# The last two layers of a four-layer transformer: attention outputs packed, turned and divided on VectorE, rope's partner by a shuffle, new orders

**Profile.** How to read it: one execution, slowest core, us unless ns; L and a number is a source line. 1 busy time by engine, 2 the same in 40 slices (tenths; PEclk the granted TensorE clock), 3 DMA queues, 4 the chain that set the end, 5 groups by cost and what they waited for, 6 DMA issues and landing times.

```text
span 1579.5 us, 40430 instructions
## 1 busy us (share of the span) xinstructions
PE 1131.4 (72%) x17244; PEld 844.7 (53%) x17244; DVE 839.6 (53%) x2474; ACT 544.0 (34%) x919; POOL 455.1 (29%) x553
## 2 busy tenths in 40 slices
PE   4899849937763942675778877788878867662992
PEld 2677639936553731433455554555555554442892
DVE  5587636647873112355538375574837565532333
ACT  2233112215421311413264643535363533350440
POOL 1123313327663003231222314132321303021451
PEclk9999969978875975786889889988998988775996
DMA  9920036633001113223232331322332210202574
GB/s 353 394 102 17 22 108 184 191 98 119 14 21 60 54 44 54 32 39 42 34 43 45 44 45 31 43 50 43 51 42 45 36 20 16 35 12 86 169 231 136
DMA packets 84253, 126.38 MB, mean 80 GB/s; under 512 B 14788, under 2 KB 61254, under 8 KB 83846
## 3 DMA queue, kind: packets, MB, share of 16 engines
q1 hardware_dynamic: 76136, 107.65, 27.6%
q0 software_dynamic: 6784, 14.04, 2.7%
q10 hardware_dynamic: 1152, 2.10, 0.4%
HBM read 53.61 MB, written 44.17 MB: 62 GB/s over the span
## 4 chain that ended last, share of the span: by engine, by line
PE 22%; DVE 16%; SPq 9%; DMA 7%; issue 4%; ACT 4%; POOL 2%; POOLq 1%; another core or an unknown queue 0%; DVEq 0%; ACTq 0%
SPq L1949 8%; DVE mx L1500 7%; DMA K<-spm 5%; PE ps L711 2%; PE ps L697 2%; PE ps L906 2%; PE ps L897 1%; PE ps L967 1%; PE ps L898 1%; PE ps L820 1%; DVE X L1031 1%; DVE bst L1003 1%; DVE mx L1491 1%; PE ps L581 1%; PE ps L883 1%
## 5 line engine op out<-in xcount | busy, mean ns | idle before, releaser
L1500 DVE TENSOR_REDUCE mx<-ps 128x2 f32<-128x1024 f32 (+3 forms) x176 | 189.3, 1121 | 104.7 <-PE ps L939 104.5
L1722 ACT ACTIVATE MW<-ps 128x1024 f32<-128x1024 f32 x160 | 154.7, 1029 | 78.3 <-PE ps L952 77.9
L1846 POOL DMA_INDIRECT xs<-xr,sidu x96 | 95.7, 997 | 138.4 <-DVE sidu L1161 99.1
L1868 POOL DMA_INDIRECT ys<-qf,toku x84 | 80.7, 960 | 151.2 <-DVE toku L1322 137.8
L967 PE MATMUL ps<-MW,Vp 128*16 128x128 f32 x2560 | 96.2, 296 | 3.9 <-ACT MW L1722 3.7
L529 PE MATMUL ps<-W,xr 128*128 128x128 f32 x192 | 38.9, 339 | 83.3 <-DVE xr L1016 52.6
L939 PE MATMUL ps<-K,Q 55*128 55x128 bf16 x512 | 51.1, 257 | 66.1 <-DMA K<-spm 66.1
L1789 POOL TENSOR_SCALAR rst<-bmv 128x4 f32<-128x4 f32 x64 | 15.6, 243 | 278.4 <-DVE bmv L1006 273.4
L711 PE MATMUL ps<-tmpA,MW 128*128 128x256 f32 x336 | 93.3, 394 | 3.5 <-DVE tmpA L1295 3.2
L1714 ACT ACTIVATE MW<-ps 128x1024 f32<-128x1024 f32 x64 | 62.7, 1027 | 90.2 <-PE ps L868 89.3
L697 PE MATMUL ps<-MW 128*128 128x128 f32 x672 | 82.0, 275 | 2.3 <-DVE qf L1310 1.5
(11 more groups left out here) (319 smaller groups left out, 2613.7 us busy)
## 6 DMA issues: line engine op xcount, KB each, us to landing
xs<-hb SPq DMA_DIRECT2D x66, 384.0 KB
MW<-l_moe_dram SPq DMA_DIRECT2D x19, 768.0 KB
MW<-l_moe_dram SPq DMA_DIRECT2D x23, 578.0 KB
Q<-spl SPq DMA_DIRECT2D x96, 64.0 KB
K<-spl SPq DMA_DIRECT2D x96, 64.0 KB
Q<-spm SPq DMA_DIRECT2D x96, 64.0 KB
K<-spm SPq DMA_DIRECT2D x96, 64.0 KB
tmpA<-xs SPq DMA_DIRECT2D x42, 132.0 KB
```

The lines of the kernel that those rows point to most:

```text
L1500: V.tensor_reduce(out=mx[1][:, :, s0:s0 + ns, t], in_=p.rearrange("p (e n) -> p e n", e=2)[:, :, 0:ns * nk].rearrange("p e (s k) -> p e s ...
L1722: A.activation(P3[k % 2][:, 1024 * half:1024 * half + 1024], p, ACT.Exp).then_inc(drained[u], 1)
L1846: G.indirect_dma_start(out=xs[L], out_offset=bass.IndirectOffsetOnAxis(ap=sidu[:, 4 * b + t:4 * b + t + 1], axis=0), in_=src[:, t, 0:128 i ...
L1868: G.indirect_dma_start(out=ys[L], out_offset=bass.IndirectOffsetOnAxis(ap=toku[:, s % 2, v:v + 1], axis=0), in_=ysb[s % 2][:, v, :], in_of ...
```

**Old kernel.**

| | us |
|---|---|
| time before, median of 3 runs | 1579.08 (1566.02 to 1582.93) |
| the profiled execution's own time | 1581.24 |
| its span | 1579.5 |
| TensorE (PE) busy in the span | 1131.4 (72%) |
| weight loads (PEld) busy | 844.7 (53%) |
| DVE busy | 839.6 (53%) |
| ACT busy | 544.0 (34%) |
| POOL busy | 455.1 (29%) |

**Computes.**

```python
# layer 2: attention in a window of 32 tokens to each side, 16 heads of 8
scores = jnp.einsum('bhqd,bhkd->bhqk', Q, K) / SCALE
attn = softmax(where(mask, scores, -inf)); out = jnp.einsum('bhqk,bhkd->bhqd', attn, V) ; y = out @ W_o.T
h = silu(x @ wg.T) * (x @ wu.T); y = h @ wd.T                  # ffn, hidden 384
# layer 3: rope, then attention over all pages of 32 keys up to the query's own
q = x @ wq; lat = x @ w_down; k = lat @ wk_up; v = lat @ wv_up
out[2i] = x1*c - x2*s; out[2i+1] = x1*s + x2*c                 # rope on q and k
attn = softmax(where(allowed, q.k * scale, min)); y = (attn @ v) @ wo
# then a mixture of 8 experts, one for each token
```

**Modification.**

- The products with V are packed: the V tile holds nine columns for each head between zeros (`v_cols`, 32 columns wide), heads h and h+8 add into the same 32 rows of PSUM, and a bank holds 256 columns where it held 512.
- DVE turns the 128x256 result in blocks of 32x32 straight from PSUM, divides in SBUF, and turns it back into `oT`. The ACT copies, both sorts of TensorE transposes (`_t`, `_u`) and their ring units are gone. `_j` does two products for each tile of 128 tokens, with weights spread to the packed rows (`_heads`), where it did one.
- Rope's partner came from a second matmul with swapped weights; now DVE shuffles partitions of the product with sine before POOL adds it.
- SyncE loads the constant rows of K and Q before the last barrier of layer 1's experts, one barrier is taken out on every engine, and DVE clears the V tiles with two more memsets.
- All places of the steps and the gap are new.

```diff
-SWAP = np.array([(2 * s + e) * HD + (d ^ 1) for e in range(2) for d in range(HD) for s in range(8)])
+PARTNER = [i ^ 8 for i in range(32)]
...
-    ("l2a_n", dict(PE=151.7, DVE=82.44, ACT=165.54)),
-    ("l2_p2", dict(ACT=184.74, POOL=160.76, SP=0)),
-    ("l2_m0", dict(PE=197.75, DVE=197.29)),
-    ("l2_m3", dict(PE=215.64, DVE=212.46)),
-    ("l2_n2", dict(PE=222.93, DVE=217.83, SP=36.73)),
-    ("l2_e0", dict(PE=235.35, ACT=242.26)),
-    ("l2_t0", dict(PE=254.91, DVE=245.08)),
-    ("l2_t3", dict(PE=259.89, DVE=251)),
-    ("l2_u", dict(PE=262.74, ACT=260.44)),
-    ("l2_j", dict(PE=263.02, DVE=259.98)),
-    ("l2f_n", dict(PE=270.43, DVE=263.51, ACT=267.1)),
-    ("l2f_o", dict(PE=272.57, DVE=272.36)),
-    ("l3a_n", dict(PE=276.53, DVE=276.73, ACT=277.51)),
-    ("l3_k", dict(PE=277.81, DVE=277.75, POOL=277.33)),
-    ("l3_p2", dict(ACT=296.47, POOL=281.42, SP=102.74)),
-    ("l3_m0", dict(PE=307.3, DVE=297.35)),
-    ("l3_m17", dict(PE=336.84, DVE=330.16)),
-    ("l3_m21", dict(PE=345.32, DVE=339.92)),
-    ("l3_n2", dict(PE=346.28, DVE=345.08, SP=156.24)),
-    ("l3_t0", dict(PE=363.33, DVE=358.88)),
-    ("l3_t3", dict(PE=408.37, DVE=399.77)),
-    ("l3_j", dict(PE=415.4, DVE=412.56)),
+    ("l2a_n", dict(PE=74.05, DVE=66.75, ACT=78.19)),
+    ("l2_p2", dict(ACT=130.89, POOL=120.59, SP=125.64)),
+    ("l2_m0", dict(PE=156, DVE=153.03)),
+    ("l2_m3", dict(PE=159.32, DVE=159.56)),
+    ("l2_n2", dict(PE=175.63, DVE=171.34, SP=171.4)),
+    ("l2_e0", dict(PE=185.27, ACT=188.15)),
+    ("l2_t0", dict(DVE=183.89)),
+    ("l2_t3", dict(DVE=203.84)),
+    ("l2_j", dict(PE=211.72, DVE=205.85)),
+    ("l2f_n", dict(PE=217.93, DVE=213.55, ACT=213.63)),
+    ("l2f_o", dict(PE=229.76, DVE=226.78)),
+    ("l3a_n", dict(PE=234.29, DVE=233.37, ACT=234.7)),
+    ("l3_k", dict(PE=239.02, DVE=236.07, POOL=240.02)),
+    ("l3_p2", dict(ACT=248.08, POOL=264.93, SP=249.92)),
+    ("l3_m0", dict(PE=265.54, DVE=258.63)),
+    ("l3_m17", dict(PE=290.99, DVE=279.37)),
+    ("l3_m21", dict(PE=300.99, DVE=298.81)),
+    ("l3_n2", dict(PE=304.64, DVE=300.02, SP=282.62)),
+    ("l3_t0", dict(DVE=319.27)),
+    ("l3_t3", dict(DVE=379.96)),
+    ("l3_j", dict(PE=388.36, DVE=385.39)),
-ORDER2 = lanes(STEPS2, 74.5)
+ORDER2 = lanes(STEPS2, 85.9)
...
-        opb = [[tmpA[:, 1024 * l + 512 * k:1024 * l + 512 * k + 512].rearrange("p (g q) -> p g q", g=4) for k in range(2)] for l in range(2)]
-        tcs = [tco[:, 2 * l, :, :] for l in range(2)]
-        ots = [tco[:, 2 * l + 1, :, :] for l in range(2)]
+        tT = [tmpA[:, 256 * z:256 * z + 256] for z in range(4)]
+        oT = [tco[:, 2 * l:2 * l + 2, :, :].rearrange("p a t d -> p (a t d)") for l in range(2)]
+
+        def free_dims(v, *ap):
+            return bass.AP(tensor=v.tensor, offset=v.offset, ap=[list(v.ap[0])] + [list(x) for x in ap])
+
+        def v_cols(l, chunk, h):
+
+            at = 232 * chunk + 27 * (h % 8) + 9 * (h // 8)
+            return vflat[l][:, at:at + 32]
+
+        def v_put(l, chunk):
+            return free_dims(vflat[l][:, 232 * chunk:232 * chunk + 8], (18, 2), (27, 8), (1, 8))
+
+        def pv_out(l, h, at, n):
+            j, g = h % 4, h % 8 // 4
+            return ps[32 * j:32 * j + 32, 6 + l, 128 * g + at:128 * g + at + n]
...
-            def out_u(key, l):
-                u, n, p = unit(key)
-                for t in range(4):
-                    tkey = (f"{key[0][:2]}_t{t}", key[1])
-                    e.wait_ge(drained_of(tkey), after(tkey))
+                wo = w(key[0][:2] + "_wo")
+                e.wait_ge(o_on[l], 4 * key[1] + 4)
                 e.wait_ge(drained[u], n)
                 for t in range(4):
-                    m = PE.transpose(p[:, 128 * t:128 * t + 128], tcs[l][:, t, :], ident)
-                m.then_inc(filled[u], 1)
-
-            def out_j(key, l):
-                u, n, p = unit(key)
-                ukey = (key[0][:2] + "_u", key[1])
-                e.wait_ge(drained_of(ukey), after(ukey))
-                e.wait_ge(drained[u], n)
-                for t in range(4):
-                    m = PE.matmul(p[:, 128 * t:128 * t + 128], ots[l][:, t, :], w(key[0][:2] + "_wo"), start=True, stop=True)
+                    for g in range(2):
+                        m = PE.matmul(p[:, 128 * t:128 * t + 128], oT[l][:, 256 * t + 128 * g:256 * t + 128 * g + 128], wo[:, 128 * g:128 * g + 128],
+                                      start=(g == 0), stop=(g == 1))
...
-            barrier()
...
-                    w0, w1 = ("l2_q", "l2_k") if name == "l2_q" else ("l3_q", "l3_qs")
-                    PE.matmul(p[:, 0:512], w(w0), xt, start=True, stop=True)
-                    PE.matmul(p[:, 512:1024], w(w1), xt, start=True, stop=True).then_inc(filled[u], 1)
+                    PE.matmul(p[:, 0:512], w("l2_q"), xt, start=True, stop=True)
+                    PE.matmul(p[:, 512:1024], w("l2_k"), xt, start=True, stop=True).then_inc(filled[u], 1)
+                elif name == "l3_q":
+                    u, n, p = unit((name, b))
+                    e.wait_ge(drained[u], n)
+                    PE.matmul(p[:, 0:512], w("l3_q"), xt_of("l3a_n", b), start=True, stop=True).then_inc(filled[u], 1)
...
-                            g, j = h // 4, h % 4
-                            at = 128 * g + 64 * c
                             o = col(h)[0] + 256 * c + 64 * col(h)[1]
-                            m = PE.matmul(ps[32 * j:32 * j + 16, 6, at:at + 64], Vp[0][:, 2 * t + c, h, :], P2[t % 2][:, o:o + 64],
-                                          start=True, stop=True, tile_position=(0, 32 * j), skip_group_check=True)
+                            m = PE.matmul(pv_out(0, h, 64 * c, 64), v_cols(0, 2 * t + c, h), P2[t % 2][:, o:o + 64],
+                                          start=(c == 0 and h < 4), stop=(h >= 8), tile_position=(0, 32 * (h % 4)), skip_group_check=True)
                     m.then_inc(pvd[0], 1)
-                elif name[:4] in ("l2_t", "l3_t"):
-                    out_t((name, b), int(name[1]) - 2, int(name[4]))
-                elif name in ("l2_u", "l3_u"):
-                    out_u((name, b), int(name[1]) - 2)
...
-                    PE.matmul(p[:, 0:512], w("l3_k")[0:64, :], lat, start=True, stop=True)
-                    PE.matmul(p[:, 512:1024], w("l3_ks")[0:64, :], lat, start=True, stop=True).then_inc(filled[u], 1)
+                    PE.matmul(p[:, 0:512], w("l3_k")[0:64, :], lat, start=True, stop=True).then_inc(filled[u], 1)
...
-                        g, j = h // 4, h % 4
-                        m = PE.matmul(ps[32 * j:32 * j + 16, 7, 128 * g:128 * g + 128], Vp[1][:, 4 * i + kt, h, :],
-                                      P3[k % 2][:, col(h)[0] + 128 * col(h)[1]:col(h)[0] + 128 * col(h)[1] + 128], start=(kt == 0 and g == 0), stop=(kt == t),
-                                      tile_position=(0, 32 * j), skip_group_check=True)
+                        o = col(h)[0] + 128 * col(h)[1]
+                        m = PE.matmul(pv_out(1, h, 0, 128), v_cols(1, 4 * i + kt, h), P3[k % 2][:, o:o + 128],
+                                      start=(kt == 0 and h < 4), stop=(kt == t and h >= 8), tile_position=(0, 32 * (h % 4)), skip_group_check=True)
                     m.then_inc(pvd[1], 1)
...
             for i in range(2):
-                V.memset(Vp[i][:, :, :, 8:9], 1.0)
                 V.memset(XT[:, i, 0:32], 0.0)
                 V.memset(XT[:, i, 544:576], 0.0)
-            barrier()
+                own.end(V.memset(vflat[i][:, 0:1856], 0.0))
+            settled()
+            for i in range(2):
+                for r in range(2):
+                    V.memset(free_dims(vflat[i][:, 18 * r + 8:18 * r + 9], (232, 8), (27, 8)), 1.0).then_inc(sem["padded"], 1)
             start_run("run3", 8)
...
-                V.scalar_tensor_tensor(out=dst, in0=p[:, 0:512], scalar=scale, in1=w("cos"), op0=ALU.mult, op1=ALU.mult)
-                V.scalar_tensor_tensor(out=rope_t, in0=p[:, 512:1024], scalar=scale, in1=w("sin"), op0=ALU.mult,
-                                       op1=ALU.mult).then_inc(drained[u], 1)
+                own.end(V.scalar_tensor_tensor(out=rope_t, in0=p[:, 0:512], scalar=scale, in1=w("sin"), op0=ALU.mult, op1=ALU.mult))
+                V.scalar_tensor_tensor(out=dst, in0=p[:, 0:512], scalar=scale, in1=w("cos"), op0=ALU.mult, op1=ALU.mult).then_inc(drained[u], 1)
+                settled()
+                V.stream_shuffle(rope_t, rope_t, PARTNER).then_inc(sem["turned_q"], 1)
...
             def out_t(key, l, t):
-                u, n, p = unit(key)
-                k = 2 * l + t % 2
-                pv = p[:, 0:512].rearrange("p (h e) -> p h e", h=H)
-                if t == 0 and key[1]:
-                    ukey = (key[0][:2] + "_u", key[1] - 1)
-                    e.wait_ge(filled_of(ukey), after(ukey))
-                e.wait_ge(filled[u], n + 1)
-                own.end(V.reciprocal(rdens[k], pv[:, :, 8]))
-                settled()
```

(208 more changed lines are left out.)

54 lines of the change are left out of this document (8 added, 46 removed).

**After the run.** New time over old: 1.0075, so slower.

The kernel takes 1587.0 us (median of 34 runs, 1578.44 to 1602.43), where the kernel before took 1576.2 us in the same runs. The ratio is 1.0075, 95% interval 1.0055 to 1.0096: slower by three quarters of a per cent. The profiled execution took 1596.75 us, its span is 1594.9 us, against a span of 1579.5 us before. It is one of the new kernel's slower ones: the two profiled executions lie 15.5 us apart, the medians 10.8 us, so what the traces show as lost in a batch is too much by an estimated 0.7 us (4.7 us over seven repeats).

The account below looks back on a forecast made before the run. No engine was taken as full; a returning chain through DVE's row maxima and layer 3's stacking held the batches. Seven repeats at 5 us (35 us) plus 6 us at the start gave 1579 - 41 = 1538 us, range 1498 to 1576.

Parts of the forecast that it names:

- The start, 6 us: Before layer 2's first gather: the constant rows load earlier, so their landing between two barriers, 6.2 us, goes.
- What bounds a batch: In one batch's 93 us no engine is full; layer 3's stacking landing, returning after 94 us, sets the pace.
- returning chain: From one layer 3 stacking landing to the next, 94 us, through DVE's row maxima (23.7 us), output product, feed-forward, normalisation, rope.
- the packing is worth 1 to 3 us a batch: Attention outputs in each batch: TensorE turns and an ACT copy go, DVE turns and doubled output products come; net gain.
- with the new places 5 us a batch: Per batch, packing and the new order of steps together: 5 us for each of seven repeats, 35 us.
- The output products were priced: On TensorE in each batch: the output products double, costing about 1 us on the chain.
- DVE's price: Two turns for each of eight tiles, 0.35 us a turn, about 5 us a batch, half between the maxima.
- The new places, 3 us a batch: TensorE: layer 2's score products move from between feed-forward and normalisation to behind layer 3's query and key products; 3 us gained.
- The way to the other side: TensorE's products with V and DVE's turns wait for each other, 6 us a batch, 1615 us; slower by over 1%: 0.13.

**Why the prediction was wrong.**

It said 1538 us, 1498 to 1576 us; the kernel takes 1587.0 us, three quarters of a per cent more than before. The main cause of the slowdown is DVE's work for the attention outputs: two turns beside a reciprocal and a division, 1.45 us for each of 64 tiles (128 tokens of one layer's attention) where it had been 0.54 us. With one turn alone (0.44 us a tile) the kernel took 1566.2 us, 1.05% under the kernel before, where the new kernel is 0.75% over it; with the reciprocal and the division left out it took 1574.8 us, 0.27% under; with one more turn 1602.0 us, 1.17% over. These runs kept the order of the steps.

- **The start, 6 us: right.** The first gather of layer 2 starts 6.9 us earlier.
- **What bounds a batch, and what the change is worth there: the step that failed.** The prediction saw that no engine is full and that batches are held by a returning chain with DVE's maxima in it. Then it credited work that left TensorE and ACT with time on that chain: "the packing is worth 1 to 3 us a batch", and with the new places 5 us a batch. ACT lost 38 us over the span and TensorE 224 matmul records, and the batches became no shorter for it. Even with DVE's work for a tile cut to one turn, six batches took 542.9 us against 542.4 us before; DVE had 12 us more to do in them than before, which hides a credit of 1 us a batch at most, an estimate with half of it on the chain. Nor did TensorE gain the time that it was credited with: transposes and second rope products of 51.3 us left those six batches, but its busy time rose by 4.6 us. The output products were priced; the packed products with V, 15.7 us longer (98.1 to 113.8 us), were put at nothing, and the granted clock fell from 0.91 to 0.82 of full. "Perfetto Trace Analysis" of the Trainium skill, section "Identifying the Most-Contended Engine", advises to start with the engine of the highest occupancy, and to judge TensorE by its weight loads' busy share (and by MFU) and not by that of its products. Here its weight loads were busy 53% of the span before the change and DVE 53%, so occupancy singled out neither.
- **DVE's price: too small, by less.** It was put at 0.35 us a turn, 5 us a batch, half of that on the chain. A turn takes 0.445 us, an output tile 0.90 us more than before, 7.2 us a batch, and the two rope shuffles 1.45 us more. The half was about right: from one turn to the new kernel DVE's work grew by 8 us a batch and the batch by 3.8 us (90.5 to 94.3 us). In the stretch from the first of layer 3's maxima to the addition of layer 2's output DVE's work grew by 5.0 us and the stretch by 5.6 us (26.1 to 31.7 us). 2.5 us of the 5.0 us are output tiles, most of the rest are three maxima that the new order puts there; but taking them out again did not shorten it: with the last four maxima behind the output the stretch stayed at 32.2 us and the kernel took 1636.3 us.
- **The new places, 3 us a batch: seen, but half given back.** From the feed-forward to rope on the keys a batch fell from 15.5 to 13.0 us, near the forecast. Layer 2's score products, which left this stretch, stand behind rope now, and from there to the next maximum it grew from 28.6 to 30.0 us.
- **The way to the other side: the right direction, by another way.** It was that TensorE's products with V and DVE's turns wait for each other, 6 us a batch, for 1615 us and with 0.13 for a slowdown of over 1%. The batches became 3.9 us longer (90.4 to 94.3 us in the profiled executions), but the products with V waited only 0.9 us for DVE in six batches, and DVE 26.8 us for them, where it had waited 16.1 us for the first TensorE transposes. In full that wait came only with the new outputs at the old places: 76 us in six batches, and 1653.3 us for the kernel.
- **What stays open.** Whether DVE's time counts or the length of an output's own way through DVE: the one run that adds time behind the outputs is 0.4% slower, within the noise. What the wider V tile and TensorE's lower granted clock cost: no run put either back. Layer 2's products with V hold 4.9 us of the chain in one such stretch of the new kernel and 1.0 us in one of the kernel before, so they may have taken what the packing was to give. The clock alone does not order the runs: over six batches it was 0.84 with one turn, 0.85 without the division, 0.82 in the new kernel and with one more turn. Nor can the change be split into outputs and places: the old outputs at the new places took 1674.6 us, slower than either kernel, like the exchange the other way.

**What to carry to other kernels.**

Work taken from TensorE and ACT gave nothing here, in part because TensorE's other work grew; the turning that took its place cost time, because it went to the engine that is busiest in the stretch where half of it lands, though that engine is the less busy one over the whole span. Price every moved instruction on the engine that gets it, in the stretch where it lands, and price what the move does to the instructions that stay. An order of steps that was fitted to one set of steps did badly with another: here an exchange cost 4 to 6%, far more than the change itself. A series of runs that changes only the amount of one suspected work (less, none, more) told more of the cause than exchanging whole orders; compare its runs by their ratios to a kernel that is run beside each of them.

**What the runs showed of the hardware.**

- A turn of 128x256 f32 in blocks of 32x32 on DVE takes 444 ns out of PSUM and 446 ns out of SBUF, a shuffle of 128x512 f32 takes 725 ns, much like DVE's multiplication of two tensors of that size (692 ns).
- TensorE's busy time rose from 1131.4 to 1139.7 us with 224 records fewer, while its granted clock fell from 0.851 to 0.808 of full and its products with V loaded 32 columns instead of 16: its busy times in two kernels do not compare as amounts of work.
- DVE's normalisation of a tile takes 0.34 us, but 16 of 192 took 1.1 to 1.3 us in the new kernel, and 4 took 1.1 to 1.2 us in the kernel before. The row of the new kernel for one batch (min/median/max ns):

```profile
L1006 DVE TENSOR_SCALAR xr<-X,bmv,rst x8: 329/336/1308, 946.1 to 974.5; 128x128 f32<-128x128 f32 x8
```

The long ones stand beside operations of POOL on 128x512, like the two subtractions below (timeline), against which the new order puts them: each of the 20 overlaps one for over 1 us, and no short one does for more than 0.17 us. In six batches the normalisations in this row's place took 23.0 us of DVE where they had taken 11.1 us. That the two hinder each other is read from the times alone; no run tried it. "Advanced Engine Details and Errata" of the Trainium skill, section "Mode Summary", says that GpSimd shares VectorE's second port to SBUF, and that its instructions and those of VectorE that use both ports block each other. These rows fit that; whether the normalisation uses both ports, no run here shows.

```profile
945.92 1.15 POOL L1790 TENSOR_TENSOR qf<-qf,spl 128x512 f32<-128x512 f32 x1
947.03 1.15 POOL L1790 TENSOR_TENSOR kf<-kf,spl 128x512 f32<-128x512 f32 x1
```
